# The squares of the attention queries moved from ScalarE to VectorE

**Profile.** One profiled execution on the slowest core, in us unless ns is written; L12 is line 12 of the kernel. 1 busy time (PEld: TensorE's weight loads), 2 busy tenths in 40 slices (PEclk: granted clock), 3 DMA queues, 4 the chain that ended last, 5 costly groups with the idle time before them and its releaser, 6 DMA issues.

```text
span 3266.6 us, 59171 instructions; the slowest of 8 cores (3263.3 to 3266.6 us)
## 1 busy us (share of the span) xinstructions
PE 3189.4 (98%) x20889; PEld 1548.5 (47%) x20889; DVE 1680.6 (51%) x2260; ACT 1639.4 (50%) x2004; POOL 135.1 (4%) x183
## 2 busy tenths in 40 slices
PE   5999999999999999999999999999999989999999
PEld 4888644444444444444444444444444434444444
DVE  1444711147666766766766776677667672000100
ACT  0111100067877877777877778778777771000000
POOL 1000000000000000000000000000000000000000
PEclk9999999999999999999999999999999999999999
DMA  9966074311220220220221212212202255676651
GB/s 152 170 113 109 1 103 75 56 20 16 31 24 14 31 27 13 24 35 13 24 28 19 24 18 29 24 16 30 26 12 24 35 134 131 129 143 139 151 128 59
DMA packets 166762, 191.98 MB, mean 59 GB/s; under 512 B 107728, under 2 KB 130512, under 8 KB 159568
## 3 DMA queue, kind: packets, MB, share of 16 engines
q0 software_dynamic: 131760, 130.17, 28.9%
q1 hardware_dynamic: 34720, 58.02, 6.0%
HBM read 285.29 MB, written 24.64 MB: 95 GB/s over the span
## 4 chain that ended last, share of the span: by engine, by line
PE 94%; ACT 3%; DMA 1%; DVE 1%; issue 1%; POOL 0%; another core or an unknown queue 0%; DVEq 0%; ACTq 0%; POOLq 0%
PE sps L880 14%; PE sps L1065 14%; PE avps L908 13%; PE sps L891 8%; PE fps L818 8%; PE fps L984 7%; PE fps L941 7%; PE fps L953 5%; PE sps L761 4%; PE sps L760 4%; PE sps L1073 3%; PE fps L965 3%; PE fps L762 2%; ACT PT L744 1%; DMA X<-xb 1%; PE avps L998 1%
## 5 line engine op out<-in xcount | busy, mean ns | idle before, releaser
L744 ACT ACTIVATE PT<-sps,grow 128x1024 bf16<-128x1024 f32 x1024 | 1104.1, 1113 | 444.0 <-PE sps L891 316.0
L533 DVE TENSOR_TENSOR acc<-acc,PT 128x1024 f32<-128x1024 f32 x896 | 1096.7, 1224 | 444.5 <-ACT PT L744 424.1
L908 PE MATMUL avps<-PT,V1h 128*128 128x512 bf16 x2048 | 606.3, 379 | 0.3 <-ACT PT L744 0.3
L880 PE MATMUL sps<-qnopeT,knopeT 128*128 128x512 bf16 x2048 | 548.3, 378 | 28.6 <-ACT PT L744 28.2
L760 PE MATMUL sps<-w_kva_bf,X 128*128 128x290 bf16 x1024 | 294.3, 287 | 38.2 <-DMA X<-xb 31.7
L880 PEld LDWEIGHTS sps<-qnopeT,knopeT 128*128 128x128 bf16 x2048 | 186.3, 97 | 305.8 <-issue 131.7
L984 PEld LDWEIGHTS fps<-wkvb,k_cnT 128*128 128x128 bf16 x4096 | 250.5, 98 | 165.1 <-issue 105.9
L984 PE MATMUL fps<-wkvb,k_cnT 128*128 128x128 bf16 x4096 | 313.3, 220 | 0.6 <-ACT V1h L734 0.6
L891 PE MATMUL sps<-qropeM,ropeP 64*128 64x512 bf16 x2048 | 310.0, 381 | 0.0
L630 DVE TENSOR_TENSOR stage<-sps,xres 128x512 f32<-128x512 f32 x64 | 44.3, 692 | 498.3 <-PE sps L1073 276.2
L761 PE MATMUL sps<-w_kva_bf,X 128*128 128x290 bf16 x1024 | 296.8, 290 | 0.0
(11 more groups left out here) (134 smaller groups left out, 2453.0 us busy)
## 6 DMA issues: line engine op xcount, KB each, us to landing
X<-xb POOLq DMA_DIRECT2D x15, 2048.0 KB, 24.2
wo<-w_o POOLq DMA_DIRECT2D x7, 4096.0 KB, 30.6
wcol<-wcols POOLq DMA_DIRECT2D x20, 1024.0 KB, 9.5
xres<-x SPq DMA_DIRECT2D x64, 256.0 KB, 3.7
out<-stage SPq DMA_DIRECT2D x64, 256.0 KB, 3.1
wqn<-w_qb POOLq DMA_DIRECT2D x32, 384.0 KB, 8.4
wkvb<-w_kvb POOLq DMA_DIRECT2D x32, 256.0 KB, 6.3
qropeM<-qrot SPq DMA_DIRECT2D x64, 128.0 KB, 2.3
```

The lines of the kernel that those rows point to most:

```text
L533: e.tensor_tensor(a[:], a[:], PT[g % 4][:], ALU.add).then_inc(v_add, 1)
L744: e.activation(PT[g % 4][:], s_ps[g % 2][:], AF.Exp, scale=SCALE, bias=grow[:, h % 2:h % 2 + 1]).then_inc(s_exp, 1)
L880: e.matmul(s_ps[gg % 2][:, v * 512:v * 512 + 512], knopeT[h % 2][:, k:k + 128], qnopeT[h % 2][:, q], start=True, stop=False)
L908: i = e.matmul(av_ps[qc][:], V1h[h % 2][:, k:k + 128], PT[g % 4][:, u * 512:u * 512 + 512], start=(p == 0 and u == 0), stop=(p == 15 and u ...
```

**Timings so far.**

| | before |
|---|---|
| time, median of 3 runs | 3270.99 us |
| lowest, highest | 3267.9, 3849.73 us |
| profiled execution's own time | 3268.14 us |
| its span, slowest core (all cores) | 3266.6 us (3263.3 to 3266.6) |
| TensorE, matmuls busy | 3189.4 us, 98% |
| VectorE busy | 1680.6 us, 51% |
| ScalarE busy | 1639.4 us, 50% |
| GpSimd busy | 135.1 us, 4% |
| share of the chain that ended last: PE, ACT, DVE | 94%, 3%, 1% |
| granted TensorE clock, mean of a core | 0.997 to 0.999 |

**Task.**

```python
def _L0_attn_ref(hidden_states, w_qa, g_qa, w_qb, w_kva, g_kva, w_kvb, w_o):
    # H 4096, NH 32, QR 1536, KVR 512, RD 64, ND 128, VD 128
    q_c = rmsnorm(hidden_states @ w_qa, g_qa)
    q = (q_c @ w_qb).reshape(b, s, NH, QK).transpose(0, 2, 1, 3)
    q_nope, q_rope = (q[..., :ND], q[..., ND:])
    kv = hidden_states @ w_kva
    k_c, k_rope = (kv[..., :KVR], kv[..., KVR:])
    k_c = rmsnorm(k_c, g_kva)
    kst = (k_c @ w_kvb).reshape(b, s, NH, ND + VD).transpose(0, 2, 1, 3)
    k_nope, v = (kst[..., :ND], kst[..., ND:])
    q_rope = q_rope * cos + rotate_half(q_rope) * sin
    k_rope = k_rope * cos + rotate_half(k_rope) * sin      # one for all heads
    query = concat([q_nope, q_rope], -1)
    key_s = concat([k_nope, k_rope], -1)
    scores = einsum('bhqd,bhkd->bhqk', query, key_s) * QK ** (-0.5)
    attn = softmax(scores, axis=-1)
    out = einsum('bhqk,bhkd->bhqd', attn, v)
    return out.transpose(0, 2, 1, 3).reshape(b, s, NH * VD) @ w_o

xn = layernorm(x)                                          # x is (2, 4096, 4096)
x + _L0_attn_ref(xn, ...) + xn @ (U * S @ V.T).T
```

**Patch.** The two squares of a head's queries are made by VectorE, as a product of the tile with itself, and no longer by ScalarE. For `qsqn` the step was 13 (`t` even) or 17 (`t` odd) in ScalarE's list and is 13 or 19 in VectorE's; for `qsqr` it was 17 and is 18, for even `t` only. The waits stay the same but for the names of two semaphores.

```diff
@@ vector_program
                             if n == 0 and t >= 2:
                                 e.wait_ge(t_pm, t)
-                                e.wait_ge(s_qsr, t // 2)
+                                e.wait_ge(v_qsr, t // 2)
                             e.tensor_tensor(qr[:, c], f_ps[n][:], rstdB[:, c], ALU.mult).then_inc(v_qr, 1)
...
                             e.tensor_scalar(kdiag[:], ident_bf[:], kmax[:], None, ALU.mult).then_inc(v_kd, 1)
+                        if i == 13 + 6 * (t % 2):
+                            e.wait_ge(v_qn, t * 2 + 2)
+                            if t >= 1:
+                                e.wait_ge(t_qq, t * 2)
+                            e.tensor_tensor(qsqn[:], qnopeT[t % 2][:], qnopeT[t % 2][:], ALU.mult).then_inc(v_qsn, 1)
                         if t % 2 == 0:
+                            if i == 18:
+                                e.wait_ge(v_qr, t + 2)
+                                if t >= 2:
+                                    e.wait_ge(t_qq, t * 2)
+                                e.tensor_tensor(qsqr[:], qr[:], qr[:], ALU.mult).then_inc(v_qsr, 1)
                             if i == 17:
@@ scalar_program
-                        if i == 13 + 4 * (t % 2):
-                            e.wait_ge(v_qn, t * 2 + 2)
-                            if t >= 1:
-                                e.wait_ge(t_qq, t * 2)
-                            e.activation(qsqn[:], qnopeT[t % 2][:], AF.Square).then_inc(s_qsn, 1)
-                        if i == 17 and t % 2 == 0:
-                            e.wait_ge(v_qr, t + 2)
-                            if t >= 2:
-                                e.wait_ge(t_qq, t * 2)
-                            e.activation(qsqr[:], qr[:], AF.Square).then_inc(s_qsr, 1)
@@ tensor_program
                             if n == 0:
-                                e.wait_ge(s_qsn, t + 1)
-                                e.wait_ge(s_qsr, t // 2 + 1)
+                                e.wait_ge(v_qsn, t + 1)
+                                e.wait_ge(v_qsr, t // 2 + 1)
                                 e.wait_ge(v_kg, t + 1)
```

More of the change, by code:

```diff
@@ L178, in build_program @@
         v_kx, v_kd, t_kb, v_kg = sem("v_kx"), sem("v_kd"), sem("t_kb"), sem("v_kg")
-        t_qn, v_qn, s_qsn = sem("t_qn"), sem("v_qn"), sem("s_qsn")
-        t_qr, v_qr, s_qsr, v_qc = sem("t_qr"), sem("v_qr"), sem("s_qsr"), sem("v_qc")
+        t_qn, v_qn, v_qsn = sem("t_qn"), sem("v_qn"), sem("v_qsn")
+        t_qr, v_qr, v_qsr, v_qc = sem("t_qr"), sem("v_qr"), sem("v_qsr"), sem("v_qc")
         t_pm, v_pm, v_rot = sem("t_pm"), sem("v_pm"), sem("v_rot")
```

**Predicted.** TensorE was taken to bound the kernel in the heads. From 3271 us, 18.7 us of waits (31 x 0.60) came off and nothing was added for VectorE's products: 3252 us, range 3246 to 3266 us.

**Outcome.** Run time went down by 0.74%.

The kernel with the change takes 3245.97 us (median; 3243.92 to 3247.14), beside 3270.19 us before: a ratio of 0.9926, 95% interval 0.9914 to 0.9939. That is 24.2 us less; within 2%, and clear of the measurement's noise. One of the four runs before, of 3849.73 us, fell in a slower state that every kernel on all cores has at times; the other three have a median of 3269.39 us, 23.4 us above the kernel after.

The account below looks back on a forecast made before the run.

Parts of the forecast that it names:

- TensorE bounds the heads and waits in one place once a head: Heads: TensorE sets the pace and waits only for scores behind an exponential, 0.60 us a head on average.
- its 29 waits: Profile before, over 1900 us of heads: TensorE's scores waited behind an exponential 29 times, 17.5 us in all.
- removing the square takes the wait away whole: Step 17: without the square the exponential starts about 0.95 us sooner, more than the 0.70 us wait; 18.7 us over 31 heads.
- the step-13 square is worth nothing: ScalarE's step 13: the third square held up no scores, so its removal by itself gains nothing.
- 48 products of 0.68 us on VectorE cost nothing: VectorE, steps 13, 18, 19: 33 us of products fit idle gaps; counted as nothing, 0 to 6 us possible in small waits.
- The size: Whole kernel: 31 heads times 0.60 us of wait, a gain of 18.7 us, 0.6% less.
- The chance of 0.01 for a gain over 2%: Whole kernel: faster by over 2% has chance 0.01, as all of TensorE's waits together are below that.
- products that might get in the way: VectorE behind step 18: late sums hold exponentials and each product costs its length on TensorE, 3285 us; slower by over 2%: 0.01.

**Why the change gained 24 us, and why the prediction gave 19.**

The main cause, shown: in each head that had the next head's projections beside it, ScalarE's step 17 made a square of 1.05 us ahead of that step's exponential. TensorE's next scores needed the score tile that this exponential reads, so TensorE stood idle 0.69 us in one kind of head (even `t`) and 0.44 us in the other (odd `t`), once a head, ahead of the scores of step 18. With the square gone from there, the period of step 18 (from the start of its scores to that of step 20's) fell from 4.11 to 3.28 us and from 3.87 to 3.26 us; over the 31 heads that is 22.5 us. With only those squares moved, and the third left on ScalarE, the kernel took 3248.4 us; with only the third one moved 3271.4 us; with the two merely moved to a quieter step of ScalarE itself 3248.6 us, at an unchanged 1639 us of ScalarE's busy time. So it is where the square stood, neither ScalarE's load nor the engine that makes it. The kernel before took 3270 to 3271 us beside them.

Point by point:

- That TensorE bounds the heads and waits in one place once a head: right in the main. Its waits for scores went from 17.5 to 1.5 us between 600 and 2500 us, and from 28.2 to 10.6 us in all. What is left is 1.5 us in step 2 of the first head and 9.1 us in the last head, which makes no squares. The prediction read its 29 waits as one a head, in 1900 us of heads; the heads fill 1811 us of that window, two of the waits are those of the first head, and 1.0 us of waits in two other places was passed over. So the average of 0.60 us a head was a little too high: the waits that the change removed are 17.6 us, not 18.7.
- That removing the square takes the wait away whole: right. An exponential that starts 0.95 us sooner covers the waits of step 18, none longer than 0.70 us.
- That the step-13 square is worth nothing: right. Moving it alone gave a ratio of 1.0003 (0.9993 to 1.0013).
- That 48 products of 0.68 us on VectorE cost nothing: right for the time, not for each gap. They took 0.683 us. The prediction set the product of step 18 against 1.33 us in which VectorE had stood idle; with the exponential 0.95 us sooner that gap closed, and the sum behind the product started up to 0.66 us late. The next sum had 0.87 us to spare, as VectorE had behind each of the other two products (0.78 and 0.87 us), and TensorE waited for none of them.
- The size: this is the step that failed. The predicted gain was 31 times the idle time that the profile shows in brackets ahead of the scores, 18.7 us, and the predicted lowest time was 3246 us; measured were 24.2 us and 3245.97 us. That is 0.03 us below the range, far less than the noise (the interval is 3242 to 3250 us), but the sum was short all the same: by 5.5 us against the medians, by 4.6 us against the 23.3 us by which the 31 heads became shorter (medians of the eight cores). The mechanism was right and its price per head mis-sized: 0.60 us was taken where the trace shows 0.83 us in even and 0.61 us in odd heads beside brackets of 0.69 and 0.44 us.
- The chance of 0.01 for a gain over 2% was given because all of TensorE's waits together are less. In the heads they are; over the whole kernel TensorE was idle for 77 us (3266.6 less 3189.4), more than the 65 us that are 2%. The change could not reach the rest.

The missing term is what a stall costs beyond its bracket. In a stream, TensorE starts two matmuls of 512 columns every 0.43 us:

```profile
1548.14 0.59 PE L908 MATMUL avps<-PT,V1h 128*128 128x512 bf16 x2
1548.57 0.59 PE L880 MATMUL sps<-qnopeT,knopeT 128*128 128x512 bf16 x2
```

Each pair is shown busy for 0.59 us, so the last 0.16 us of one row lie under the next row. At a stall nothing lies over them. They count as busy, but no new work starts. Before the change the first half of step 18's scores was this row:

```profile
1553.45 0.59 PE L880 MATMUL sps<-qnopeT,knopeT 128*128 128x512 bf16 x2
```

The second half started 1.29 us behind it, at 1554.74 us, with a bracket of 0.70 us, and 1.29 - 0.43 is 0.86 us. With each square of step 17 made twice on ScalarE the kernel took 30.8 us more, and the excess over the idle time stayed at 0.14 to 0.17 us, whether TensorE stood idle 0.44 or 1.63 us: it does not grow with the stall. The starts and the periods are measured; the ends of matmuls are modelled in this profile, so the split of a stall into idle time and the constant is the profile's, and only their sum is what the stall cost. Thirty-one stalls times 0.155 us are 4.8 us. It also accounts for most of the 6.5 us by which the score matmuls' busy time fell though their number did not.

The Trainium skill bears on this: its page "TensorE: Matmul & The Clock Gate", section "Single matmul latency", puts a constant of 166 ns on top of a matmul's column time at full clock, and "Step-by-step: what each phase is for" says that back-to-back matmuls hide the drain. This case's trace agrees, with 378 ns for a matmul of 512 columns beside a spacing of about 215 ns at a granted clock of 0.997 to 0.999, and 0.14 to 0.17 us in a stall beyond its idle time; as the profile models the ends, the 378 ns and that remainder are no test of their own, and the spacing is.

The sum that the rows bear out: 17.6 us of idle time (28.2 less 10.6) and 4.8 us of overlap make 22.4 of the 24.1 us by which the 31 heads became shorter in the two profiles' slowest cores. The other 1.7 us (0.9 us against the 23.3 us of the eight cores' medians) were not traced to a cause. Steps 22 and 24 of the even heads are 1.2 us shorter in all (3.51 and 3.37 us before, 3.48 and 3.32 us after); but the kernel with only the step-13 square moved has 3.48 and 3.32 us there too, and gained nothing.

The range failed for a second reason: it reached 14 us up from the forecast, for products that might get in the way, and 6 us down. No term of the sum was asked whether it could be too small.

**What to carry to other kernels.**

Where TensorE sets the pace, a stall is to be priced from start to start against the same step without a stall, and not by the idle time in the profile's bracket: here each stall cost its bracket and some 0.15 us more. In an engine's fixed order, work without urgency belongs ahead of an instruction that will have to wait anyway (here the even step's exponential) and not ahead of one that another engine is waiting for; moving it within its engine, to 0.78 to 0.87 us of idle time, gave all but about 1 us of what giving it to another engine gave. A gap read from the trace of the kernel before is not safe room either: here the change itself brought the exponential forward by 0.95 us, and of the 1.33 us ahead of VectorE's sum no idle time was left.

**What the runs showed of the hardware.**

TensorE's busy time in the profile is no measure of work done: it fell by 6.5 us (548.3 to 541.8) in one group of 2048 equal matmuls as their stalls went, since the uncovered end of a matmul, which the profile models, counts as busy. TensorE's whole busy time fell from 3192.5 to 3187.6 us, as medians of the six cores of each profile whose traces have every matmul; the two slowest cores (3189.4 and 3188.6 us) show less of it. A product of two 128x1024 bf16 tiles took 0.683 us on VectorE, where the square of such a tile took ScalarE 1.05 us and a sum of the same width with an f32 operand took VectorE 1.22 us. The Trainium skill's page "VectorE: DVE Perf Modes", section "The perf-mode tier table (the rule you actually need)", says that `tensor_tensor` reaches twice the rate in bf16 and the single rate in f32; the product's 0.683 us and the sum's 1.22 us are in line with it. A sum of two bf16 tiles into an f32 one took 1.22 us too.
